# A message-passing layer: order of the start, nine rounds instead of eight, page loads from two engines, half-size pages in the last round

### What is the reference?

```python
m = relu(h_E @ W1_w.T + W1_b)          # h_E: 200000 x 256
m = relu(m @ W2_w.T + W2_b)            # 200000 x 128
m = m @ W3_w.T + W3_b
dh = segment_sum(m, src_idx, num_segments=6250) / 30.0
h = layernorm(h_V + dh, ln1_g, ln1_b)
dh2 = relu(h @ d1_w.T + d1_b) @ d2_w.T + d2_b     # 128 -> 512 -> 128
out = layernorm_plain(x + layernorm(h + dh2, ln2_g, ln2_b))
```

### What was edited?

1. Start: of the constants only what the histogram, then the rank needs is made ahead of them, the rest in iteration 0. Layers 1 and 2 of blocks 0 to 2, and the taking of their results, stand earlier in the engines' orders. The page table of round 0 and the node numbers of later blocks are worked out from iteration 0 on.
2. Rounds: nine instead of eight, the first of 12 blocks instead of 16, the last of 22 instead of 35. Pages wait for 10 iterations behind a round, not 12, and at most 3.75 pages go to an iteration, not 3.6.
3. The last round's pages have 128 rows. There a ScalarE queue issues 4 of every 16 page loads, SyncE the other 12; the makers of the one-hots take another turn, also for the pages of the round before that fall into the tail.
4. Page buffers 20 instead of 18, histogram buffers 8 instead of 6.
5. The node stage works on one bucket of the last group instead of four. The first page of a buffer is zeroed at the start of its round, not at the start of the kernel.

By the formulas of page counts (the lower bound of `ROUND_PAGES`), the kernel before has 1182 pages of 256 rows, of which 160 lie in the tail. After, there are 1122 of 256 and 136 of 128 rows; the tail has 70 of 256 and the 136.

```diff
-ROUNDS = (16, 40, 65, 75, 70, 50, 40, 35)
+ROUNDS = (12, 24, 60, 85, 67, 50, 40, 31, 22)
-ROUND_PAGES = [n * BLOCK // PAGE + -(-BUCKETS // 2) * 2 for n in ROUNDS]
+TILES = [PAGE_TILES] * (len(ROUNDS) - 1) + [1]
+ROUND_PAGES = [(n * BLOCK + BUCKETS * (t * P - 1)) // (t * P) // 2 * 2 for n, t in zip(ROUNDS, TILES)]
-HIST_SLOTS = 6
-PAGE_SLOTS = 18
+HIST_SLOTS = 8
+PAGE_SLOTS = 20
-SETTLE = 12
+SETTLE = 10
-FULL_PACE = 3.6
+FULL_PACE = 3.75
+LATER_IDS = {0: (ROUNDS[0], FIRST[3]), 6: (FIRST[3], 200), 7: (200, 300), 8: (300, BLOCKS)}
+EARLY_LAYER1 = {1: -4, 2: -2}
+EARLY_LAYER2 = {0: -4, 1: -2, 2: 0}
+EARLY_TAKE = {0: -3, 1: -1, 2: 1}
+SLOTS_FROM = 0
+LAST_MAKERS = (BY_POOL, BY_ACT, BY_DVE, BY_POOL, BY_ACT, BY_DVE, BY_POOL, BY_ACT)
 def maker(q):
     if q >= FIRST_PAGE[LAST]:
-        return (BY_ACT, BY_DVE, BY_POOL)[q % 3]
+        return LAST_MAKERS[q % len(LAST_MAKERS)]
+    if q >= BEFORE_TAIL:
+        return (BY_ACT, BY_DVE)[q % 2]
     return BY_DVE if page_round(q) >= DVE_HELPS_FROM and q % 4 == 3 else BY_ACT
+def loader(q):
+    j = q - FIRST_PAGE[LAST]
+    return BY_ACT if j >= 0 and j // 4 % 4 == 3 else BY_SP
+def paced_pages():
+    at, q, credit = {}, 0, 0.0
+    for i in range(TAIL):
+        written = [r for r in range(LAST) if FIRST[r + 1] + SETTLE <= i]
+        if written:
+            r = written[-1]
+            end = FIRST_PAGE[r + 1]
+            credit += min(FULL_PACE, (end - q) / max(FIRST[r + 2] + SETTLE - i, 1))
+            count = min(int(credit / 2 + 1e-6) * 2, end - q)
...
+    for k, q in enumerate(range(q_tail, PAGES, TAIL_PAGES)):
+        at[TAIL + k] = list(range(q, min(q + TAIL_PAGES, PAGES)))
...
+        def load_page(eng, kind, q, starts, first):
...
+            eng.dma_start(page_in[q % PAGE_SLOTS][:, 0:TILES[r]],
+                          buffers[r][bass.ds(starts.pop(q), TILES[r] * P), :].rearrange("(p t) f -> p t f", t=TILES[r])
+                          ).then_inc(page_ready[q % PAGE_SLOTS], 16)
 SyncE:
                 for q in PAGES_AT.get(i + LOAD_LEAD, []):
-                    load_page(q)
+                    if loader(q) == BY_SP:
+                        load_page(sp, SP, q, page_starts, q in FIRST_PAGE)
 ScalarE:
+                for q in PAGES_AT.get(i + PLACE_LEAD + 1, []):
+                    if loader(q) == BY_ACT:
+                        load_page(act, ACTIVATION, q, page_starts, q == FIRST_LOAD_BY_ACT)
 TensorE:
-            pe.wait_ge(dve_consts, DVE_CONSTS)
-            pe.wait_ge(consts_made, POOL_CONSTS)
-            for b in range(FIRST[1] // 2):
+            until(pe, dve_consts, EARLY_CONSTS)
+            for b in range(FIRST[1]):
                 count_buckets(b)
             pe.wait_ge(weights_in, 16 * WEIGHTS)
             layer1(0)
-            for b in range(FIRST[1] // 2, FIRST[1]):
-                count_buckets(b)
...
                 if i + RANK_LEAD < BLOCKS:
                     rank(i + RANK_LEAD)
+                for b in range(len(EARLY_LAYER2)):
+                    if EARLY_LAYER2[b] == i:
+                        layer2(b)
+                    if EARLY_LAYER1.get(b + 1) == i:
+                        layer1(b + 1)
 VectorE:
-            lay_out(0)
             make_hot(0)
+            make_hot(1)
+            make_bias()
+            lay_out(0)
             for i in range(-RANK_LEAD, ITERATIONS):
-                if i == 0:
-                    dve.wait_ge(src_in[1], 16)
-                    work_out_ids(FIRST_IDS, BLOCKS)
...
-                if i == -2:
-                    make_bias()
-                    find_slots(0)
...
+                for b, early in EARLY_TAKE.items():
+                    if early == i:
+                        set_place(b)
+                        take_h2(b)
-                if 0 <= i < BLOCKS:
+                if i not in EARLY_TAKE and 0 <= i < BLOCKS:
                     take_h2(i)
-                if 0 <= i + 2 < BLOCKS:
+                if len(EARLY_TAKE) <= i + 2 < BLOCKS:
                     set_place(i + 2)
+                if i == SLOTS_FROM:
+                    make_page_constants()
+                    find_slots(0)
 node stage, all its operations:
-                for t in range(TPB):
+                for t in range(columns(s)):
```

More of the change, by code:

```diff
@@ L59 @@
 PAGES = FIRST_PAGE[-1]
-BUFFER_ROWS = [PAGE * (1 + g + BUCKETS) for g in ROUND_PAGES]
+BUFFER_ROWS = [PAGE * (1 + BUCKETS) + g * t * P for g, t in zip(ROUND_PAGES, TILES)]
 END_COLS = -(-BUCKETS // 4) * 4
@@ L133, in merged @@
     return at
-HIST_AT = merged(*(spread(range(FIRST[r + 1], FIRST[r + 2]), FIRST[r], FIRST[r + 1] - HIST_MARGIN)
-                   for r in range(len(ROUNDS) - 1)))
+HIST_AT = merged(spread(range(FIRST[1], FIRST[2]), SLOTS_FROM + 1, FIRST[1] - RANK_LEAD - 3),
+                 *(spread(range(FIRST[r + 1], FIRST[r + 2]), FIRST[r], FIRST[r + 1] - HIST_MARGIN)
+                   for r in range(1, len(ROUNDS) - 1)))
 TAIL_PAGES = 4
@@ L142 @@
 TAIL = BLOCKS + 2
[L143 to L148, removed]
+def paced_pages():
[7 more added lines that the diff above has]
+            count = min(int(credit / 2 + 1e-6) * 2, end - q)
+            credit -= count
+            if count:
+                at[i] = list(range(q, q + count))
+            q += count
+    q_tail = q
+    for k, q in enumerate(range(q_tail, PAGES, TAIL_PAGES)):
+        at[TAIL + k] = list(range(q, min(q + TAIL_PAGES, PAGES)))
+    return at, q_tail
+PAGES_AT, BEFORE_TAIL = paced_pages()
+assert BEFORE_TAIL <= FIRST_PAGE[LAST]
+FIRST_LOAD_BY_ACT = next(q for q in range(PAGES) if loader(q) == BY_ACT)
 ITERATIONS = max(PAGES_AT) + 2
@@ L152 @@
                    for r in range(len(ROUNDS))))
+assert all(r > 0 or i > SLOTS_FROM for i in PADS_AT for r, c in PADS_AT[i])
 assert [q for i in sorted(PAGES_AT) for q in PAGES_AT[i]] == list(range(PAGES))
@@ L411, in third_input @@
             apart(eng)
-            op.tensor_tensor(y[2][q], scaled2[:], xb[:, s.n * TPB:(s.n + 1) * TPB, :], ALU.add).then_inc(y_made[2][q], 1)
+            op.tensor_tensor(y[2][q][:, 0:n], scaled2[:, 0:n], xb[:, s.n * TPB:s.n * TPB + n, :], ALU.add).then_inc(y_made[2][q], 1)
+        def load_page(eng, kind, q, starts, first):
+            r = page_round(q)
+            j = q - FIRST_PAGE[r]
+            if first:
+                until(eng, slots_made, r + 1)
+                for b in range(max(FIRST[r + 1] - ROW_SLOTS, 0), FIRST[r + 1]):
+                    used(eng, scattered, b, 16 * TPB)
+                eng.wait_ge(pads_in[r], 16 * (BUCKETS + 1))
+            if j % 4 == 0:
+                count = min(4, ROUND_PAGES[r] - j)
+                _, found = nc.values_load_multi_w_load_instructions(
+                    slot_from_i[r % SLOT_RINGS][0:1, j:j + count], engines=[kind], min_val=0, max_val=BUFFER_ROWS[r] - PAGE,
+                    skip_runtime_bounds_check_because="a page lies before the last bucket's gap")
+                starts.update({q + k: start for k, start in enumerate(found)})
+                until(eng, page_summed, min(q + 4, FIRST_PAGE[r + 1]) - PAGE_SLOTS)
+            eng.dma_start(page_in[q % PAGE_SLOTS][:, 0:TILES[r]],
+                          buffers[r][bass.ds(starts.pop(q), TILES[r] * P), :].rearrange("(p t) f -> p t f", t=TILES[r])
+                          ).then_inc(page_ready[q % PAGE_SLOTS], 16)
         block = ctx.enter_context(nc.Block())
@@ L441, in _ @@
             page_starts = {}
[L443 to L460, removed]
             def load_node_weights():
@@ L474, in _ @@
             sp.wait_ge(zeros_made, 1)
-            for r in range(len(ROUNDS)):
-                zero_page(r)
             x_from = FIRST[LAST - 2]
             for i in range(ITERATIONS):
+                if i in FIRST[:-1]:
+                    zero_page(FIRST.index(i))
                 for r, c in PADS_AT.get(i, []):
@@ L534, in make_hot_place @@
                 until(pool, page_summed, q - PLACE_SLOTS + 1)
-                for t in range(PAGE_TILES):
+                for t in range(TILES[LAST]):
                     op = nc.gpsimd.tensor_scalar(hot_place[q % PLACE_SLOTS][:, t, :], minus_iota[:],
@@ L572, in make_hot_place @@
                 until(act, page_summed, q - PLACE_SLOTS + 1)
-                for t in range(PAGE_TILES):
+                tiles = TILES[page_round(q)]
+                for t in range(tiles):
                     op = nc.scalar.activation(apart_sq[k][:, t, :], iota_p[:], ACT.Square,
@@ L705, in sum_page @@
                 until(pe, page_added, (q // 2 - 1) * 2)
[L706 removed]
+                tiles = TILES[page_round(q)]
+                for t in range(tiles):
                     mm = nc.tensor.matmul(page_ps(q), hot_place[q % PLACE_SLOTS][:, t, :],
[L708 removed]
+                                          page_in[q % PAGE_SLOTS][:, t, 0:SUMMED], start=(t == 0), stop=(t == tiles - 1))
                 mm.then_inc(page_summed, 1)
[L711 to L713 removed]
+            until(pe, dve_consts, EARLY_CONSTS)
+            for b in range(FIRST[1]):
```

(71 more changed lines are left out.)

89 lines of the change are left out of this document (53 added, 36 removed).

### What did one profiled run look like?

How to read it: one execution, slowest core, us unless ns; L and a number is a source line. 1 busy time by engine, 2 the same in 40 slices (tenths; PEclk the granted TensorE clock), 3 DMA queues, 4 the chain that set the end, 5 groups by cost and what they waited for, 6 DMA issues and landing times.

```text
span 2281.8 us, 47800 instructions
## 1 busy us (share of the span) xinstructions
PE 1941.4 (85%) x11355; PEld 1418.3 (62%) x11355; DVE 1466.6 (64%) x5385; ACT 1409.9 (62%) x3452; POOL 1616.9 (71%) x1697
## 2 busy tenths in 40 slices
PE   7678887878888888888888889889999889888896
PEld 3345565656556566656666666667677667667675
DVE  7556565556555556555666666677777676656795
ACT  2125655655566566656555656667677677787597
POOL 3777777777777777777777777777777767756243
PEclk9999999999999999999999999999999999999998
DMA  8678877887687887878888879989899889977201
GB/s 265 212 228 245 240 227 230 238 235 221 212 242 234 232 252 237 240 214 256 248 254 250 262 241 305 286 266 284 263 300 305 272 251 311 293 221 208 68 25 38
DMA packets 338179, 536.68 MB, mean 235 GB/s; under 512 B 57136, under 2 KB 259888, under 8 KB 337904
## 3 DMA queue, kind: packets, MB, share of 16 engines
q1 hardware_dynamic: 232128, 224.90, 33.4%
q10 hardware_dynamic: 55728, 202.92, 31.5%
q0 software_dynamic: 50048, 105.80, 13.0%
HBM read 370.22 MB, written 163.18 MB: 234 GB/s over the span
## 4 chain that ended last, share of the span: by engine, by line
PE 24%; DMA 23%; POOL 22%; issue 16%; DVE 11%; ACT 1%; DVEq 1%; SPq 0%; ACTq 0%; POOLq 0%
DMA bucket_rows<-rows_sb,dest 22%; POOL bucket_rows L524 22%; PE sum_ps L707 10%; PE h_ps L683 7%; PE h_ps L692 4%; DVE rows_sb L955 2%; DVE dest L906 1%; DVE rows_sb L911 1%; DVE stats L1013 1%; PE h_ps L779 1%; DMA pages_sb<-bucket_rows 1%; PE h_ps L770 1%; DVE node_sums L935 1%; DVE hist_hot L824 1%; DVE chosen L902 1%
## 5 line engine op out<-in xcount | busy, mean ns | idle before, releaser
L524 POOL DMA_INDIRECT bucket_rows<-rows_sb,dest x1564 | 1521.6, 973 | 516.5 <-issue 415.0
L707 PE MATMUL sum_ps<-pages_sb,places_sb 128*128 128x130 f32 x4728 | 714.7, 287 | 74.0 <-DVE node_sums L935 54.1
L683 PE MATMUL h_ps<-edge_in,weights_sb 128*128 128x512 f32 x1564 | 765.8, 613 | 0.2 <-DMA edge_in<-edges_t 0.2
L563 ACT ACTIVATE h<-h_ps,weights_sb 128x512 f32<-128x512 f32 x391 | 268.6, 687 | 777.1 <-PE h_ps L683 774.9
L707 PEld LDWEIGHTS sum_ps<-pages_sb,places_sb 128*128 128x128 f32 x4728 | 625.8, 197 | 189.8 <-issue 186.8
L574 ACT ACTIVATE apart_sq<-iota_p,pages_sb 128x128 f32<-128x128 f32 x1870 | 635.5, 388 | 20.0 <-DMA pages_sb<-bucket_rows 17.0
L935 DVE TENSOR_TENSOR node_sums<-node_sums,sum_ps 128x130 f32 x1182 | 338.9, 287 | 243.9 <-PE sum_ps L707 215.1
L578 ACT ACTIVATE places_sb<-apart_sq,one 128x256 f32<-128x256 f32 x935 | 474.9, 508 | 30.4
L906 DVE TENSOR_REDUCE dest<-chosen 128x4 int32<-128x196 f32 x391 | 139.5, 357 | 515.9 <-DMA bucket_rows<-rows_sb,dest 509.7
L692 PE MATMUL h_ps<-weights_sb,h 128*128 128x128 f32 x3128 | 439.2, 286 | 33.7 <-DVE rows_sb L955 32.2
L692 PEld LDWEIGHTS h_ps<-weights_sb,h 128*128 128x128 f32 x3128 | 402.7, 201 | 47.3 <-ACT h L563 28.5
(11 more groups left out here) (103 smaller groups left out, 907.2 us busy)
## 6 DMA issues: line engine op xcount, KB each, us to landing
edge_in<-edges_t ACTq DMA_DIRECT2D x387, 512.0 KB
pages_sb<-bucket_rows SPq DMA_DIRECT2D x1182, 132.0 KB
bucket_rows<-zeros SPq DMA_DIRECT2D x400, 132.0 KB
bucket_rows<-rows_sb,dest POOLq DMA_INDIRECT x1564
x_sb<-x SPq DMA_DIRECT2D x6, 512.0 KB, 5.8
edge_in<-edges_t SPq DMA_DIRECT2D x4, 512.0 KB
out<-places_sb SPq DMA_DIRECT2D x7, 256.0 KB, 2.0
out<-normed SPq DMA_DIRECT2D x6, 256.0 KB, 2.0
```

The source lines that it names most:

```text
L524: pool.indirect_dma_start(buffers[round_of(b)], bass.IndirectOffsetOnAxis(ap=dest[b % ROW_SLOTS][:, t:t + 1], axis=0), edge_rows[b % ROW_S ...
L563: nc.scalar.activation(h1[b % 2][:], h1_ps[b % 2][:], ACT.Relu, bias=b1_sb[:, 0:1]).then_inc(h1_ready, 1)
L683: mm = nc.tensor.matmul(h1_ps[b % 2][:], w1_sb[:, k, :], edge_in[b % SLOTS][:, k, :], start=(k == 0), stop=(k == KC - 1))
L707: mm = nc.tensor.matmul(page_ps(q), hot_place[q % PLACE_SLOTS][:, t, :], page_in[q % PAGE_SLOTS][:, t, 0:SUMMED], start=(t == 0), stop=(t ...
```

### How long did it take before?

| what | value |
|---|---|
| time, median of 3 (lowest to highest) | 2283.01 us (2279.02 to 2286.18) |
| profiled execution, its own time | 2283.51 us |
| span in the profile | 2281.8 us |
| TensorE busy, share of the span | 1941.4 us, 85% |
| VectorE busy | 1466.6 us, 64% |
| ScalarE busy | 1409.9 us, 62% |
| GpSimd busy | 1616.9 us, 71% |
| ScalarE, square of one tile of a one-hot (two in a page of 256 rows) | 388 ns mean |
| ScalarE, the second operation of such a one-hot, 128 x 256 | 508 ns mean |
| TensorE, one matmul record of a page (four in a page of 256 rows) | 287 ns mean |
| node stage, the same piece of the chain of waits in two steps in a row | starts at 2181.07 and at 2189.85 us |
| last long piece of page matmuls in the chain of waits | 2129.50 us, 5.57 us long |

### Faster or slower?

The kernel needs nearly the same time, 0.35% less.

The kernel after takes 2275.27 us (median of 13 runs, 2271.09 to 2282.98), the kernel before 2283.23 us on the same chips (13 runs, 2279.01 to 2286.75). The ratio is 0.9965, 95% interval 0.9953 to 0.9976: 8 us faster, where 23 were forecast, and above the forecast range of 2244 to 2273.

The account below looks back on a forecast made before the run. GpSimd's scatters at 1.28 us each were taken to bound the loop, which keeps its length. Start, tail and node stage summed as 2283 - 13 - 4 - 6 = 2260 us, in 8 of 10 cases between 2244 and 2273.

Parts of the forecast that it names:

- The start: Before the first scatter: layer 2 of block 0 runs earlier, first scatter at 16 us, 16 earlier; minus 13 after pipeline filling.
- The loop: First to last scatter: GpSimd's pace, 1.28 us a scatter; no scatter gets shorter, so the loop keeps its length.
- The first part of the tail: After the last scatter: 70 large pages with one-hots by turns at 0.65 us each on ScalarE, 45 us.
- The last round: End of the tail: 136 small pages cost SyncE 104 loads at 0.60 us, 62 us, and VectorE about as much.
- the tail: Page work after the scatters: some 109 us before, 107 less some overlap after, about minus 4.
- The node stage: Stage after the tail: one of 13 groups shrinks to a quarter, a step takes 8.8 us; about minus 6.
- The sum: Whole kernel: 2283 - 13 - 4 - 6 = 2260 us.
- The rival in the forecast: Tail and last rounds: more pages, 136 more adds, loads and waits add 25 to 30 us, ending at 2290; slower: 0.05.

### Why was the prediction right and wrong?

The main cause of the small gain: the last scatter left 22.5 us earlier, and the tail behind it took 17.7 of them back. It did so because a page costs nearly the same whatever its rows, and the change made the last round of 136 pages of 128 rows where 92 of 256 would do. With the last round's pages put back to 256 rows the kernel took 2258.4 us instead of 2275.3 (13 us less by the ratios to the kernel before on the same chips). With all page loads issued by SyncE besides, it took 2249.5 us, against 2277.6 us for the 128-row pages issued by SyncE alone: 28 us for the size of the pages alone. In that pair the last round, the stretch of its 136 or 92 pages up to the last add, took 83.8 and 57.9 us, 0.62 and 0.63 a page. That is what SyncE takes to issue one load of 66 or of 132 KB, and in these stretches it waited for no other engine, apart from 0.3 us in the second.

Point by point:

- The start. Forecast: first scatter at 16 us, a net gain of 13 after losses in filling the pipeline. Measured: 15.0 us, 17.2 earlier, and nothing was lost behind it; the stream of scatters even became 5.3 us shorter (2002.7 against 2008.0 us). The forecast put the delay down to layer 2 of the first block alone. That starts 13.3 us earlier; the other 3.9 come from work of VectorE that stood between layer 2 and the scatter, the node numbers of later blocks above all, and that the change puts later. So it is right in the main and 10 us too small in sum. The 5.3 us come from one profile each. In the nine profiles with the new start the last scatter lay between 2013.5 and 2020.9 us, against 2040.2 in the one before, so the size of these 5.3 us is uncertain, and why the stream is shorter stays open.
- The loop. Forecast: it keeps its length at the pace of GpSimd, 1.28 us a scatter. Measured 1.28. Right.
- The first part of the tail. Forecast: 70 large pages at ScalarE's 0.65 us, 45 us. Measured 46.3. The size is right; that ScalarE sets the pace is not shown, as ScalarE and TensorE were both busy 38.5 of these us.
- The last round, the step that failed: "the 136 small ones cost SyncE 104 loads at 0.60, 62 us, and VectorE about as much". Measured 77.7 us, so the term was 16 us too small, and the tail came out 18 us longer instead of 4 shorter. (The tail before, put at 109 us, measured 106.1.) Two things were wrong in the term. VectorE's own cost, by the forecast's numbers of 0.29 and 0.21 us, was 68 us for the 136 adds alone, not 62, and it makes 34 one-hots (the matrices that sort a page's rows to its nodes) of 0.29 us between them as well; in the trace after, four adds and a one-hot take 2.31 us, 0.58 a page, where the round's mean is 0.57. It was waved through as "about as much". And the quarter of the loads given to ScalarE was counted as taken off for nothing. With all loads back on SyncE the round took 83.8 us, so the split saved 6 us there, not the 21 that a quarter is, and the time rose by 2 us only, within the noise. SyncE, which the forecast had at work without a pause, waited 11.9 us of the 77.7 for page buffers to come free.
- Why the split gives so little. With 256-row pages it even cost 9 us (2258.4 us with it, 2249.5 without). There ScalarE issues its loads late, one iteration of the program behind SyncE's. It then stands idle for them itself (22.7 of the 65.5 us, in ten waits), GpSimd waits for them as well, the pages are summed late, and SyncE waited 17.0 us for the page buffers. Issuing one iteration earlier brought the round from 65.5 to 57.4 us. With the 128-row pages the same shift brought nothing alone (2274.8 us), though ScalarE's waits for loads fell from 22.2 to 2.4 us: another limit, the chain of adds, each waiting for the one before, lies at nearly the same height. Freeing the adds from each other brought the round from 77.7 to 74.7 us, both edits together to 71.0; two more PSUM banks 75.8. These steps of 2 to 4 us come from one profile each, and in the times only the run with both edits (2269.1 us) and the one with the freed adds (2270.4 us) came out lower, by intervals that still overlap. So no single wait holds the half-size pages at 0.57 us. SyncE's 104 loads need 65 us at 0.62 to 0.63 us each; in the run of 71.0 us SyncE still waited 8.5 us for page buffers, so that round was not at its pace, and what set it stays open.
- The node stage. Forecast 6 us less, measured 3.7 (146.0 to 142.3 us). With 256-row pages it took 139.5 us, 6.5 less than before, so the size was right, and with the half-size pages a part of it was lost again; the last section shows how, as far as it goes.
- The sum. Forecast 2260 us by -13, -4 and -6; measured -22.5, +17.7 and -3.7 in the profiles. The rival in the forecast, more pages, adds and loads that lengthen the tail and the last rounds, was the right mechanism for the tail; it was sized at 25 to 30 us against a start of 13 and came as 18 against 22. It counted 136 adds more; there were 76, since the shorter last round and the other page counts take some away.

The Trainium skill, in "Perfetto Trace Analysis", section "DMA Optimizations", says that balancing DMAs over the engines that can issue them may help where generating the descriptors is the bottleneck. SyncE's row was solid with all loads on it (96 loads in 59.8 us, no wait), so its condition held, and the split shortened the round by 6 us of 84 with 66 KB loads. With 132 KB loads it cost 8 us in the round (65.5 against 57.9), and none once the second engine issued its loads one iteration earlier (57.4). The Trainium skill says in the same section that larger DMAs saturate the bandwidth of HBM better. No run here tests that: the large pages won by the issue time of 0.62 to 0.63 us that each load costs whatever its size, with the DMA engines at a share of 0.42 with the small and 0.66 with the large loads.

### What carries over to other kernels?

Before work is cut into smaller pieces, list what each piece pays whatever its size: here one load to issue (0.62 us), one add (0.29 us and its gap). A smaller piece pays only if these are not the pace already, on any engine: here loads and adds both were, or nearly. When issuing is shared with a second engine, ask where the loads stand in that engine's order. If they come later than the first engine's, or right before an operation that uses such data, the share comes back as waits, of that engine and of all that need the pages in turn. Issued one iteration earlier, in time with the first engine's, they cost nothing here with the large pages, and gained nothing either.

### What did the runs show of the hardware?

A load of a page costs SyncE 0.62 to 0.63 us to issue with 66 and with 132 KB. Of that the DMA instruction itself has a median of 0.333 us in both runs with all loads on SyncE; the other 0.29 us are SyncE's own steps between two loads, which these traces do not split.

TensorE's granted clock falls in the half-size round, comes back, and falls again at the start of the node stage. In the 10 us just before each fall TensorE was busy 6.16 and 6.07 us, at a clock of 1.00 (2.4 GHz). Here are these two stretches, each with the one behind it, in the kernel after:

```profile
2085.00:2095.00 10.00, 6.16 (x36) 4.69 (x36) 5.82 (x22) 4.50 (x12) 3.56 (x6) 1.00 0.54 128
2095.00:2105.00 10.00, 8.58 (x33) 6.98 (x33) 5.71 (x21) 4.49 (x12) 3.80 (x7) 0.59 0.46 109
...
2121.00:2131.00 10.00, 6.07 (x36) 4.57 (x36) 5.78 (x21) 3.07 (x9) 2.33 (x4) 1.00 0.15 36
2131.00:2151.00 20.00, 15.63 (x61) 13.03 (x62) 14.81 (x52) 7.82 (x18) 2.58 (x2) 0.50 0.00 0
```

The columns are those of all engines. 0.50 is the level of 1.2 GHz: TensorE starts the node stage at half speed. With the 256-row pages on SyncE's queue, where TensorE was busy 50.3 of 57.9 us in the round and 8.90 of its last 10, the first 20 us of the node stage went so:

```profile
2108.70:2128.70 20.00, 12.51 (x65) 8.90 (x66) 16.42 (x56) 9.58 (x22) 2.56 (x2) 0.91 0.00 0
```

The node stage was 2.8 us shorter there, and the first eight matmuls there for whose result VectorE waits took 1.16 us instead of 2.08. The other profiles mostly agree. Where these first 20 us had a clock of 0.50 or 0.57, the node stage took 141.3 to 142.3 us (three profiles of the changed kernel and its variants), at 0.91 it took 139.5 to 139.9 (three), at 0.74 and 0.76 between (140.7 and 141.5). One does not fit: the split loads with 256-row pages had 0.66 there and 139.3 us; in that run those first eight matmuls were still nearly at full speed (1.37 us). No run changes the clock alone, so that it is the reason is argued from these rows and not shown.

In the round itself the clock has a small part at most. With all small loads on SyncE it had a mean of 0.63, and the pages still went at SyncE's pace. But in the kernel after, where several limits lie close together, the adds become fewer as it falls (start:end, length, busy time of the adds and their number, clock, DMA share, GB/s):

```profile
2065.00:2095.00 30.00, 15.53 (x55) 1.00 0.52 123
2095.00:2125.00 30.00, 14.79 (x51) 0.72 0.44 107
```

That is 0.55 and 0.59 us a page; if it is the clock's doing, it is some 2 us of the round, an estimate from these two rows.
